# A two-layer graph kernel: f1 added by TensorE with selector matmuls, ELU's exponential bounded by a relu, and the order of the first batches rewritten

## The chip, the cores and the metric

One core of one Trainium2 chip. The metric is the device time in microseconds of one execution. A second number is the span of a profiled execution, from its first to its last instruction. The engines are named PE (TensorE), ACT (ScalarE), DVE (VectorE), POOL (GpSimd) and SP (SyncE).

## The reference

x is (16, 512, 128), adj (16, 512, 512) of 0 and 1. Two layers, each a residual on a layer norm with a relu:

```python
h = relu(layernorm(x))                    # layer 0, "GAT"
hw = h @ W;  f1 = hw @ a[:128];  f2 = hw @ a[128:]
e  = leaky_relu(f1[:, :, None] + f2[:, None, :], 0.2)
att = softmax(where(adj > 0, e, -9e15), axis=1)     # over i, for each j
x = x + elu(att @ hw)

h = relu(layernorm(x))                    # layer 1
e_k = leaky_relu((h * a_k) @ h.T, 0.2)              # k = 0..3
alpha = sigmoid(where(adj == k + 1, e_k, -max))
x = x + alpha @ h + bias
```

With adj of 0 and 1 only a0 counts in layer 1; the kernel sums up what exceeds 1 in `watch` and has a general branch behind a flag, which isn't taken.

## The kernel before

A batch is 512 rows, held as C = 4 chunks of 128 partitions. All of x (`rows`) and adj (`codes`, as bf16) stay in SBUF. Each engine has its own program; they meet at semaphores, and the order within each is written out by hand. The main loop of each engine runs over stages s from -1 to 31: in stage s batch t = s is in layer 0 and batch u = s - 16 in layer 1, while batches further on are prepared. `normalise` counts n from 0 to 31, batch n of layer 0 and then batch n - 16 of layer 1. With EARLY = 3 the first three batches are normalised by DVE (`normalise_early`), the others by POOL.

Layer 0, one batch b:
- DVE `moments` (L299) and `merge` (L310) give mean and variance, POOL `deviation` (L199 to L204) the reciprocal deviation by a power, POOL `normalise` (L216) xn; PE `rows_to_columns` (L633) transposes it, ACT `features` (L528) applies the relu to hT.
- PE `features` (L649) multiplies by W_ext, which is W with two more columns W a1 and 4 W a2: so h, f1 and 4 f2 come out together in two PSUM banks. They are shared by batches of the same parity; `features(b)` waits for hn of batch b - 2. DVE `features` (L335) copies the two columns to f_cols.
- DVE `penalty` (L323 in layer 0, L326 in layer 1) turns adj into 0 or -2^55, bf16.
- The argument of the softmax: POOL `arguments` (L228) adds f1 to three chunks of the penalty, ACT `last_sum` (L513) to the fourth, both to fp32 in `arg`. PE `arguments(b, c)` (L660) transposes column block c of all four chunks, 4 fp32 transposes, so that i lies along the free axis. Two PSUM banks are used in turn.
- ACT `arguments` (L505) takes relu(4(s + f2)), DVE `leaky` (L347) gives leaky and the maximum, ACT `exponentials` (L521) the exponential with its sum, DVE `scale_h` (L339, L342) divides h by the sums to hn, PE `weigh` (L671) multiplies. Weighing of batch t - 1 is done in stage t.
- ELU of batch t - 2 in stage t: ACT `outputs` (L533) takes exp(o) out of PSUM, DVE `add_relu` (L352) adds max(o, 0) to the rows, DVE `add_exp` (L358) adds min(exp(o), 1); the -1 is in the bias of the next layer (`rest`, L247).

Layer 1, one batch: PE products of split fp32r parts (L696) with the penalty added by bf16 matmuls against the identity (`penalise`, L679), ACT relu (L551), DVE sum (L383), ACT sigmoid (L558), PE `weigh1` (L711), DVE `result` (L391). The parts come from ACT `high` (L539), DVE `transposed_parts` (L368, L371) and POOL `high_low` (L237, L239); DVE `relu_rows` (L378) makes h2.

SP issues all loads of x at the start (with a wait for the ring of four), POOL those of adj.

Of the kernel before, what the change touches and what calls it, by code (L numbers as in the profile page):

```python
# [20 lines left out]
def build(nc, x, adj, W, a, a0, a1, a2, a3, bias, out):  # L21
# [4 lines left out]
    WIDE = D + 2  # L26
    RING = 4
    EARLY = 3
# [7 lines left out]
    with ExitStack() as ctx:  # L36
# [21 lines left out]
        minus_one = sb("minus_one", [P, 1])  # L58
        minus_half = sb("minus_half", [P, C])
# [11 lines left out]
        f_cols = sb("f_cols", [P, 2, C, 2])  # L71
        arg = sb("arg", [P, 2, C, N])
# [5 lines left out]
        hn = sb("hn", [P, C, D])  # L78
        oexp = sb("oexp", [P, N])
# [15 lines left out]

        def h_wide(b):
            first = 2 + 2 * (b % 2)
            return ps[:, first:first + 2, :].rearrange("p k (c e) -> p (k c) e", c=2)

        def totals(b):  # L100
            return h_wide(b)[:, :, WIDE:WIDE + 1].rearrange("p c o -> p (c o)")

        def out1(b):
            return ps[:, (4, O_BANK)[b % 2], :]

        def flat(t):
            return t.rearrange("p c d -> p (c d)")

        weights_in, params_in, consts, WT_ps, WT_sb, wa_ps, wide_sb, bias_sb, warmed = sems(
            "weights_in params_in consts WT_ps WT_sb wa_ps wide_sb bias_sb warmed")  # L110
# [4 lines left out]
        hT0, h_ps, f_sb, pen0, arg_sb, arg3_sb = sems("hT0 h_ps f_sb pen0 arg_sb arg3_sb")  # L115
        s_ps, relu0, leaky0, prob0, inv_sb, hn_sb, o_ps0, elu_exp, elu_sum, rows0 = sems(
            "s_ps relu0 leaky0 prob0 inv_sb hn_sb o_ps0 elu_exp elu_sum rows0")
# [13 lines left out]
        WEIGHTS, PARAMS, CONSTS = 3, 5, 6  # L131
# [46 lines left out]
        def _(pool):  # L178
            nc.gpsimd.memset(ident[:, :], 0.0).then_inc(consts, 1)
# [3 lines left out]
            pool.wait_ge(consts, 4)  # L183
# [5 lines left out]
            def load_adj(b):  # L189
                if b >= RING:  # L190
                    pool.wait_ge(adj_in[b % RING], 16 * (b // RING))
                pool.dma_start(codes[:, b, :, :], dram_batch(adj_rows, b)).then_inc(adj_in[b % RING], 16)

            def deviation(n):
                q = n % 2
                pool.wait_ge(mv, n + 1)
                if n >= 2:
# [3 lines left out]
                nc.gpsimd.tensor_scalar(less_mean[:, q, :], mean_var[:, q, :, 0], -1.0, 0.0,  # L201
                                        ALU.mult, ALU.add).then_inc(lm, 1)
# [4 lines left out]
            def normalise(n):  # L207
                q = n % 2
                pool.wait_ge(rstd_sb, n + 1)
                pool.wait_ge(lm, n + 1)  # L210
# [9 lines left out]
            def arguments(b):  # L220

                q = b % 2
                pool.wait_ge(pen0, b + 1)
                pool.wait_ge(f_sb, b + 1)
                if b >= 2:
                    pool.wait_ge(s_ps, C * (b - 1))
# [14 lines left out]

            def rest(b):
# [8 lines left out]
            load_adj(0)  # L251
            for n in range(EARLY):
                deviation(n)
                load_adj(n + 1)
            for s in range(-1, 2 * B):
                t, u = s, s - B
                if has(t + 1):
                    arguments(t + 1)
                if EARLY <= s + 3 < 2 * B:
                    normalise(s + 3)  # L260
                if s + 5 < B:
                    load_adj(s + 5)
                if has(u + 2):
                    high_low(u + 2)
                if s + 4 < 2 * B:
                    deviation(s + 4)
# [23 lines left out]
        def _(dve):  # L290
# [126 lines left out]
            for s in range(-1, 2 * B):  # L417
                t, u = s, s - B
                n = s + 4
                if s == -1:  # L420
                    normalise_early(2)
# [373 lines left out]
```

## Time and profile before

| | us |
|---|---|
| median of 3 runs (280.27 to 282.7) | 280.39 |
| the profiled execution, its own time | 281.49 |
| its span | 279.7 |
| PE busy | 248.3 |
| ACT busy | 218.6 |
| DVE busy | 214.2 |
| POOL busy | 208.9 |

The span is what the trace shows; 1.8 us of the execution lie around it. Mean granted TensorE clock 0.984 (1 is 2.4 GHz, 0.5 is 1.2 GHz). Busy time of an engine counts instructions in flight; matmuls overlap, so the time from one start to the next tells more of them than their length.

### The profile page before, as it was taken

To read this page: it belongs to the slowest core of one execution; us is meant where nothing else is said; L and a number is where in the kernel's file an instruction comes from. 1 tells how busy PE (TensorE), PEld (TensorE's weight loads), DVE (VectorE), ACT (ScalarE), POOL (GpSimd) and SP (SyncE) were. 2 spreads that over 40 slices of the span, in tenths; PEclk is the share of its full clock that TensorE was granted. 3 is DMA by queue.
4 is the path that set the end of the run, shared out by engine and by line. 5 is a ranking of instruction groups with operands and counts; after the bars stand their busy time and mean duration, and the time that the engine had idled before them with its cause. 6 is when DMAs were issued, how large, how long until landed. Compare 5 with 4: busy or idle time off the path is not lost.

```text
span 279.7 us, 6026 instructions
## 1 busy us (share of the span) xinstructions
PE 248.3 (89%) x1989; PEld 221.4 (79%) x1989; DVE 214.2 (77%) x609; ACT 218.6 (78%) x387; POOL 208.9 (75%) x336
## 2 busy tenths in 40 slices
PE   0627799999999999998889899999999999999991
PEld 0526799999999999998667788888888888888880
DVE  2746569999999999999957887887978878766431
ACT  2127689999999999999817998888888888888880
POOL 4487659999999998887771799788797987874110
PEclk9999599999999999999999999999999999999998
DMA  5999952555454544000000001111111001111121
GB/s 139 233 230 236 230 80 24 80 66 76 71 78 73 74 78 70 2 5 0 0 2 0 2 0 40 40 39 40 37 40 37 24 17 40 39 40 37 39 77 40
DMA packets 26529, 17.32 MB, mean 62 GB/s; under 512 B 1665, under 2 KB 26497, under 8 KB 26497
## 3 DMA queue, kind: packets, MB, share of 16 engines
q0 software_dynamic: 8448, 8.39, 20.1%
q1 hardware_dynamic: 17616, 8.46, 10.9%
q8 instruction: 17, 0.28, 0.4%
q10 hardware_dynamic: 432, 0.07, 0.2%
q14 instruction: 16, 0.12, 0.2%
HBM read 21.11 MB, written 4.19 MB: 90 GB/s over the span
## 4 chain that ended last, share of the span: by engine, by line
PE 53%; ACT 22%; DVE 11%; issue 7%; POOL 2%; DMA 1%; ACTq 0%; DVEq 0%; POOLq 0%
PE ps L711 21%; PE ps L696 16%; ACT prob L521 9%; ACT logit L505 7%; PE ps L679 5%; PE ps L671 4%; DVE hn L342 4%; PE ps L633 3%; PE ps L660 3%; ACT arg L513 2%; PE ps L649 2%; ACT hT L528 2%; DVE stats L299 1%; DMA rows<-in_x_dram 1%; POOL rstd L204 1%
## 5 line engine op out<-in xcount | busy, mean ns | idle before, releaser
L216 POOL TENSOR_SCALAR xn<-rows,less_mean,rstd 128x128 f32<-128x128 f32 x116 | 67.2, 591 | 0.2
L711 PE MATMUL ps<-h,prob 128*128 128x128 f32 x512 | 60.0, 275 | 1.6 <-ACT prob L558 1.0
L383 DVE TENSOR_TENSOR logit<-ps,logit 128x1024 f32<-128x1024 f32 x32 | 39.1, 1224 | 28.6 <-ACT logit L551 28.6
L671 PE MATMUL ps<-hn,prob 128*128 128x128 f32 x512 | 60.8, 277 | 0.0
L696 PE MATMUL ps<-h_parts,ah_parts 128*128 128x512 f32 x192 | 60.1, 421 | 0.2 <-DVE hn L342 0.2
L711 PEld LDWEIGHTS ps<-h,prob 128*128 128x128 f32 x512 | 58.4, 192 | 1.9 <-issue 1.9
L671 PEld LDWEIGHTS ps<-hn,prob 128*128 128x128 f32 x512 | 59.1, 194 | 0.4 <-issue 0.4
L551 ACT ACTIVATE logit<-ps 128x1024 f32<-128x1024 f32 x32 | 32.7, 1024 | 23.1 <-PE ps L679 23.1
L505 ACT ACTIVATE logit<-ps,f_cols 128x512 f32<-128x512 f32 x64 | 41.0, 692 | 10.6 <-PE ps L660 10.5
L347 DVE CUSTOM_DVE_ANT_0 logit<-ps,logit 128x512 f32<-128x512 f32 x64 | 42.4, 679 | 7.7 <-ACT logit L505 7.6
L521 ACT ACTIVATE prob<-logit,neg_top 128x512 f32<-128x512 f32 x64 | 45.1, 736 | 1.6 <-DVE neg_top L347 1.6
L660 PE MATMUL ps<-ident,arg 128*128 128x128 f32 x256 | 36.0, 287 | 7.7 <-POOL arg L228 5.6
L228 POOL TENSOR_SCALAR arg<-pen,f_cols 128x512 f32<-128x512 bf16 x48 | 32.8, 696 | 13.0 <-issue 7.9
L660 PEld LDWEIGHTS ps<-ident,arg 128*128 128x128 f32 x256 | 31.2, 149 | 8.8 <-POOL arg L228 6.0
L544 ACT ACTIVATE codes<-codes,minus_one 128x1024 bf16<-128x1024 bf16 x32 | 36.4, 1147 | 0.0
L696 PEld LDWEIGHTS ps<-h_parts,ah_parts 128*128 128x128 f32 x192 | 31.4, 190 | 3.0 <-issue 0.4
L204 POOL TENSOR_TENSOR rstd<-var_eps,minus_half 128x4 f32<-128x4 f32 x32 | 32.7, 1022 | 0.0
L558 ACT ACTIVATE prob<-logit 128x1024 f32<-128x1024 f32 x32 | 32.0, 1051 | 0.0
L299 DVE BATCH_NORM_STATS2 stats<-rows 128x6 f32<-128x128 f32 x128 | 27.6, 278 | 4.3 <-DMA rows<-in_x_dram 4.3
L679 PEld LDWEIGHTS ps<-ident_bf,pen 128*128 128x128 bf16 x256 | 14.5, 98 | 17.4 <-issue 17.4
L237 POOL CAST ah_parts<-ahT 128x512 fp32r<-128x512 f32 x16 | 9.8, 610 | 24.5 <-DVE ahT L368 24.5
L247 POOL TENSOR_TENSOR base<-rows,bias_less 128x512 f32<-128x512 f32 x16 | 20.5, 1279 | 9.4 <-DVE res L391 9.4
(55 smaller groups left out, 340.8 us busy)
## 6 DMA issues: line engine op xcount, KB each, us to landing
codes<-in_adj_dram POOLq DMA_DIRECT2D x16, 512.0 KB, 5.9
rows<-in_x_dram SPq DMA_DIRECT2D x16, 256.0 KB, 7.0
out_dram<-res SPq DMA_DIRECT2D x16, 256.0 KB, 2.2
W_ext<-in_L_gnn_W_dram ACTq DMA_DIRECT2D x1, 64.0 KB, 2.6
gate<-in_L_gnn_a_dram SPq DMA_DIRECT2D x4, 0.5 KB, 6.1
bias_rows<-in_L_gnn_bias_dram SPq DMA_DIRECT2D x1, 64.0 KB, 6.3
a_cols<-in_L_gnn_a_dram ACTq DMA_DIRECT2D x2, 0.5 KB, 3.8
```

The costliest lines, as they stand in the source:

```text
L204: nc.gpsimd.tensor_tensor(rstd[:, q, :], var_eps[:, q, :], minus_half[:, :], ALU.pow).then_inc(rstd_sb, 1)
L216: last = nc.gpsimd.tensor_scalar(xn[:, q, c, :], rows[:, n % B, c, :], less_mean[:, q, c:c + 1], rstd[:, q, c:c + 1], ALU.add, ALU.mult)
L228: last = nc.gpsimd.tensor_scalar(arg[:, q, c, :], pen[:, q, c, :], f_cols[:, q, c, 0:1], 1.0, ALU.add, ALU.mult)
L347: nc.vector.tensor_tensor_reduce(logit[:, c, :], ps[:, c % 2, :], logit[:, c, :], -SLOPE, 3.0e38, ALU.add, ALU.min, neg_top[:, c:c + 1]).t ...
L383: nc.vector.tensor_tensor(logit[:, two, :], ps[:, two, :], logit[:, two, :], ALU.add).then_inc(leaky1, 1)
L505: nc.scalar.activation(logit[:, c, :], ps[:, c % 2, :], ACT.Relu, bias=f_cols[:, b % 2, c, 1:2], scale=4.0).then_inc(relu0, 1)
L521: nc.scalar.activation(prob[:, b % 2, c, :], logit[:, c, :], ACT.Exp, bias=neg_top[:, c:c + 1], scale=-1.0, accum_out=totals(b)[:, c:c + 1 ...
L544: nc.scalar.activation(codes[:, b, two, :], codes[:, b, two, :], ACT.Relu, bias=minus_one[:, 0:1], accum_out=excess[:, 2 * b + half:2 * b ...
L660: last = nc.tensor.transpose(ps[:, c % 2, ci * P:(ci + 1) * P], arg[:, b % 2, ci, c * P:(c + 1) * P], ident[:, :])
L671: last = nc.tensor.matmul(psO[:, ci * D:(ci + 1) * D], prob[:, b % 2, c, ci * P:(ci + 1) * P], hn[:, c, :], start=(c == ci == 0), stop=(c ...
L696: nc.tensor.matmul(ps[:, c, :], ah_parts[:, q, left, c * P:(c + 1) * P], h_parts[:, q, right, :], start=(left == right == 0), stop=False, ...
L711: last = nc.tensor.matmul(out1(b)[:, ci * D:(ci + 1) * D], prob[:, b % 2, c, ci * P:(ci + 1) * P], h2[:, b % 4, c, :], start=(c == ci == 0 ...
```

## The change

- f1 by PE: `arguments(b, c)` on PE now does, for each chunk ci, a bf16 matmul of the penalty block against the bf16 identity and a second that adds f1: its weights are `pick[:, ci, :]` (128 x 128, ones in three rows), its moving operand `f_rows` (128 x 128, bf16). f_rows holds f1 as three bf16 parts, row by row: DVE copies f1 and f2 to f_cols, POOL `remainders` subtracts the upper halves twice, PE `feature_rows` transposes the upper halves (one matmul), DVE `feature_rows` copies them out. `arg`, POOL `arguments` and ACT `last_sum` go.
- ELU: ACT `outputs` takes relu(-o) out of PSUM to `o_less`; `output_exps`, later in the stage, takes exp(-o_less), which is at most 1; `add_exp` moves to POOL as a plain sum. PE's `weigh` waits for `outputs` rather than for the exponential.
- Start: EARLY is 2; adj of batch 0 is loaded first; DVE and PE do features(0) and its rows ahead of the loop; PE issues `turn_over` matmuls on a zero tile at several places; SP's loads of x from batch 4 on wait for moments.
- Order: DVE's penalty goes behind scale_h, transposed_parts and relu_rows of the passage elsewhere, moments one batch ahead in layer 1; ACT's `high` behind the watches in layer 1; PE does both products of a batch one after the other.

```diff
-    EARLY = 3
+    EARLY = 2
...
+            def load_adj(b):
+            load_adj(0)
             nc.gpsimd.memset(ident[:, :], 0.0).then_inc(consts, 1)
...
-                for c in range(C - 1):
-                    last = nc.gpsimd.tensor_scalar(arg[:, q, c, :], pen[:, q, c, :], f_cols[:, q, c, 0:1], 1.0,
-                                                   ALU.add, ALU.mult)
-                last.then_inc(arg_sb, 1)
+            def remainders(b):
+                pool.wait_ge(f_sb, b + 1)
+                nc.gpsimd.tensor_tensor(f_cols[:, b % 2, 2, :], f_cols[:, b % 2, 0, :], upper(b % 2, 0),
+                                        ALU.subtract).then_inc(r1_sb, 1)
+                pool.wait_ge(r1_sb, b + 1)
+                nc.gpsimd.tensor_tensor(f_cols[:, b % 2, 3, :], f_cols[:, b % 2, 2, :], upper(b % 2, 2),
+                                        ALU.subtract).then_inc(r2_sb, 1)
...
+            def add_exp(b):
+                pool.wait_ge(elu_sum, b + 1)
+                pool.wait_ge(elu_exp, b + 1)
+                nc.gpsimd.tensor_tensor(flat(rows[:, b, :, :]), oexp[:, :], flat(rows[:, b, :, :]),
+                                        ALU.add).then_inc(rows0, 1)
...
+            make_pick()
+            load_adj(1)
+            deviation(0)
+            deviation(1)
+            remainders(0)
+            deviation(2)
+            load_adj(2)
+            load_adj(3)
...
+            def feature_rows(b):                       # DVE
+                dve.wait_ge(fT_ps, b + 1)
+                if b >= 2:
+                    dve.wait_ge(s_ps, C * (b - 1))
+                nc.vector.tensor_copy(f_rows[:, b % 2, :], f_rows_ps(b)).then_inc(fT_sb, 1)
...
+            features(0)                                # DVE, ahead of its loop
+            normalise_early(1)
+            feature_rows(0)
+            penalty(0)
...
+                if has(t + 1) and t >= 0:              # DVE, in its loop
+                    feature_rows(t + 1)
+                if u == -1:
+                    transposed_parts(1)
+                if t in (0, 1):
+                    penalty(t + 1)
+                if has(t):
+                    scale_h(t)
...
+                if 0 < s < B - 1:
+                    penalty(s + 2)
...
+                nc.scalar.activation(o_less[:, :], psO, ACT.Relu, scale=-1.0).then_inc(o_neg, 1)
...
+                nc.scalar.activation(oexp[:, :], o_less[:, :], ACT.Exp, scale=-1.0).then_inc(elu_exp, 1)
...
+            pe.wait_ge(idle_sb, 1)                     # PE
+            turn_over(44)
...
                 for ci in range(C):
-                    last = nc.tensor.transpose(ps[:, c % 2, ci * P:(ci + 1) * P], arg[:, b % 2, ci, c * P:(c + 1) * P],
-                                               ident[:, :])
+                    at = ps[:, c % 2, ci * P:(ci + 1) * P]
+                    nc.tensor.matmul(at, pen[:, b % 2, ci, c * P:(c + 1) * P], ident_bf[:, :], start=ci == 0, stop=False,
+                                     skip_group_check=True)
+                    last = nc.tensor.matmul(at, pick[:, ci, :], f_rows[:, b % 2, :], start=False, stop=ci == C - 1,
+                                            skip_group_check=True)
...
                 if has(t - 1):
+                    for c in range(C - 1):
+                        weigh(t - 1, c)
+                if has(t + 1) and t >= 0:
+                    feature_rows(t + 1)
+                if has(t - 1):
+                    weigh(t - 1, C - 1)
```

## Rows read from the trace of the kernel before

**Rows 1.** The page, part 1: busy us, share of the span, instructions.

```profile
PE 248.3 (89%) x1989; PEld 221.4 (79%) x1989; DVE 214.2 (77%) x609; ACT 218.6 (78%) x387; POOL 208.9 (75%) x336
```

**Rows 2.** Stretches of 10 us: length, busy us of each engine, clock, DMA, GB/s.

```profile
50.00:60.00 10.00, 9.75 (x88) 9.54 (x88) 9.26 (x29) 9.41 (x23) 9.59 (x17) 1.00 0.44 70
...
170.00:180.00 10.00, 10.00 (x84) 8.47 (x84) 7.96 (x17) 8.04 (x11) 7.96 (x14) 1.00 0.10 29
```

**Rows 3.** PE in one period of layer 0: start us, us until the last ends.

```profile
73.92 1.04 PE L660 MATMUL ps<-ident,arg 128*128 128x128 f32 x8
75.22 1.13 PE L649 MATMUL ps<-W_ext,hT 128*128 128x130 f32 x8 [0.26 <-DVE hn L342]
...
76.62 1.04 PE L660 MATMUL ps<-ident,arg 128*128 128x128 f32 x8
77.50 3.74 PE L671 MATMUL ps<-hn,prob 128*128 128x128 f32 x32
81.07 1.04 PE L660 MATMUL ps<-ident,arg 128*128 128x128 f32 x8
```

**Rows 4.** ACT in the same period.

```profile
74.56 1.26 ACT L505 ACTIVATE logit<-ps,f_cols 128x512 f32<-128x512 f32 x2 [0.42 <-PE ps L660]
75.71 0.60 ACT L533 ACTIVATE oexp<-ps 128x512 f32<-128x512 f32 x1
...
78.50 0.75 ACT L513 ACTIVATE arg<-pen,f_cols 128x512 f32<-128x512 bf16 x1
...
81.11 0.16 ACT L521 ACTIVATION_READ_ACCUMULATOR prob<-logit,neg_top 128x1 f32 x1
81.71 1.26 ACT L505 ACTIVATE logit<-ps,f_cols 128x512 f32<-128x512 f32 x2 [0.44 <-PE ps L660]
```

**Rows 5.** DVE in the same period.

```profile
74.38 0.69 DVE L342 TENSOR_TENSOR hn<-ps,inv_total 128x512 f32<-128x512 f32 x1
...
79.06 0.78 DVE L358 SCALAR_TENSOR_TENSOR rows<-oexp,rows 128x512 f32<-128x512 f32 x1
...
80.36 0.77 DVE L323 TENSOR_SCALAR pen<-codes 128x2048 bf16<-128x2048 bf16 x1
```

**Rows 6.** Groups of instructions on POOL: busy us, mean ns, idle before.

```profile
L216 POOL TENSOR_SCALAR xn<-rows,less_mean,rstd 128x128 f32<-128x128 f32 x116 | 67.2, 591 | 0.2
...
L247 POOL TENSOR_TENSOR base<-rows,bias_less 128x512 f32<-128x512 f32 x16 | 20.5, 1279 | 9.4 <-DVE res L391 9.4
...
L199 POOL TENSOR_SCALAR var_eps<-mean_var 128x4 f32<-128x4 f32 x32 | 7.0, 219 | 8.6 <-DVE mean_var L310 6.0
```

**Rows 7.** The bf16 matmuls of layer 1: PE's time line, and their weight loads' group.

```profile
183.17 0.40 PE L679 MATMUL ps<-ident_bf,pen 128*128 128x128 bf16 x4
183.38 0.93 PE L696 MATMUL ps<-h_parts,ah_parts 128*128 128x512 f32 x3
...
L679 PEld LDWEIGHTS ps<-ident_bf,pen 128*128 128x128 bf16 x256 | 14.5, 98 | 17.4 <-issue 17.4
```

**Rows 8.** The start on DVE, PE and ACT, from their time lines.

```profile
15.20 1.11 DVE L399 TENSOR_SCALAR xn<-rows,mean_var,rstd 128x128 f32<-128x128 f32 x4 [1.59 <-POOL rstd L204]
...
28.83 0.69 DVE L342 TENSOR_TENSOR hn<-ps,inv_total 128x512 f32<-128x512 f32 x1
...
45.81 0.69 DVE L342 TENSOR_TENSOR hn<-ps,inv_total 128x512 f32<-128x512 f32 x1
...
19.10 1.97 PE L660 MATMUL ps<-ident,arg 128*128 128x128 f32 x8 [5.60 <-POOL arg L228]
...
20.25 0.69 ACT L505 ACTIVATE logit<-ps,f_cols 128x512 f32<-128x512 f32 x1 [3.04 <-PE ps L660]
```

**Rows 9.** A stretch of 1 us at the start, columns as in rows 2.

```profile
28.00:29.00 1.00, 0.00 (x0) 0.00 (x0) 0.35 (x2) 1.00 (x3) 0.92 (x3) 0.70 1.02 257
```

**Rows 10.** The passage between the layers, DVE and PE.

```profile
140.77 0.69 DVE L342 TENSOR_TENSOR hn<-ps,inv_total 128x512 f32<-128x512 f32 x1
...
155.08 3.81 PE L711 MATMUL ps<-h,prob 128*128 128x128 f32 x32 [1.00 <-ACT prob L558]
```

More of the change, by code:

```diff
@@ L58, in build @@
         minus_one = sb("minus_one", [P, 1])
+        picks = sb("picks", [P, C], BF16)
+        pick = sb("pick", [P, C, P], BF16)
+        idle = sb("idle", [P, P], BF16)
         minus_half = sb("minus_half", [P, C])
@@ L401, in normalise_early @@
                 last.then_inc(xn_sb, 1)
+            nc.vector.memset(idle[:, :], 0.0).then_inc(idle_sb, 1)
+            nc.vector.memset(f_cols[:, :, :, :], 0.0).then_inc(blank, 1)
             moments(0)
@@ L424, in _ @@
                     leaky(t, 1)
-                if has(t + 1):
-                    features(t + 1)
+                if u in (0, 1):
+                    relu_rows(u + 2)
                 if has(t - 2):
                     add_relu(t - 2)
-                if has(t - 2) and t >= B:
-                    add_exp(t - 2)
+                if has(t + 1) and t >= 0:
+                    features(t + 1)
+                if u == 0:
+                    penalty(s + 1)
+                if s <= B:
+                    for n in due(s, 4):
+                        if n != B + 4:
+                            moments(n)
+                if u == 0:
+                    merge(s + 4)
+                    merge(s + 5)
+                if u == -2:
+                    transposed_parts(0)
+                if has(t):
+                    leaky(t, 2)
+                    leaky(t, 3)
+                if s < B:
+                    merge(s + 4)
+                if has(t + 1) and t >= 0:
[4 more added lines that the diff above has]
+                    penalty(t + 1)
+                if has(t):
+                    scale_h(t)
+                if u == -1:
+                    moments(s + 5)
+                if u in (-2, -1):
+                    relu_rows(u + 2)
+                if 0 < s < B - 1:
+                    penalty(s + 2)
                 if has(u):
@@ L573, in _ @@
                     arguments(t, 1)
-                if has(t - 2) and t <= B:
+                if has(t - 2):
                     outputs(t - 2)
@@ L582, in _ @@
                     arguments(t, 3)
-                if has(t + 1):
-                    last_sum(t + 1)
-                if has(t):
-                    exponentials(t, 1)
+                    for c in range(1, C):
+                        exponentials(t, c)
+                if t == 0:
+                    act.wait_ge(bias_sb, 1)
                 if has(u):
@@ L602, in _ @@
                     watch(u, 0)
+                if u >= 0 and u != 1 and has(u + 2):
+                    high(u + 2)
                 if has(u):
@@ L623, in _, with turn_over @@
         def _(pe):
+            def turn_over(count, bank=5):
+                for _ in range(count):
+                    nc.tensor.matmul(ps[:, bank, 0:P], idle[:, :], idle[:, :], start=True, stop=True, skip_group_check=True)
+            pe.wait_ge(idle_sb, 1)
+            turn_over(44)
             pe.wait_ge(weights_in, 16 * WEIGHTS)
```

232 lines of the change are left out of this document (130 added, 102 removed).

## The prediction

> **What bounds the kernel now.** I read the page's busy shares first, then stretches of 10 us, then one period of each layer engine by engine, and last the start and the passage between the layers, because these last two don't repeat. The shares [rows 1] give TensorE 89% and three others 75 to 78%: no verdict. The stretches [rows 2] split the run in three. In layer 1 (from about 158 us) PE is busy 10.00 of 10 us: it alone is the bound. In layer 0 no engine is: PE 9.75, ACT 9.41, DVE 9.26, POOL 9.59. In the first 40 us PE is often idle or slow.
>
> Layer 0's period: PE's 8 argument transposes start at 73.92 and again at 81.07 [rows 3]: 7.14 us. PE's own work is 6.71: features and the four transposes of xn take 1.40 (75.22 to 76.62), eight argument transposes 0.87 (to 77.50), weighing 3.57 (to 81.07), and the eight at 73.92 again 0.87; the rest is a wait of 0.26 for hn and a drain. ACT's own work is also 6.71, from the first argument at 74.56 to the end of the last exponential at 81.27; then it idles 0.44 for PE [rows 4]. So the period is a loop over both. It runs two periods: hn of one batch ends at 75.07, PE goes through its 5.84 and the next block of arguments, ACT's relu starts at 81.71, ACT works 6.71, DVE needs 0.94 to the end of hn [rows 4, 5]. From 75.07 to 89.36 that is 14.29, twice 7.145.
>
> **Part 1: f1 on PE.** Removed per batch: 16 fp32 transposes (4 in 0.435), the three POOL sums (2.02 us), ACT's last_sum (at 78.50, 0.61 until the next exponential starts) [rows 3, 4]. Added: 32 bf16 matmuls, one more for fT, two tiny POOL subtractions (0.2 each with 0.08 between, as the small ones of the deviation [rows 6]: 0.55), and a DVE copy of 128 columns out of PSUM (0.29 for the like copy at the start, taken as 0.25). The bf16 price is the one that decides. In layer 1 four instructions of the same kind (weights pen, moving ident_bf) start at 183.17 and the next product at 183.38 [rows 7]: 0.0525 each. 33 of them are 1.73, against 16 x 0.109 = 1.74. PE gains nothing and loses nothing: 6.70. The bounds: 0.0525, and the 98 ns that one weight load of this kind takes [rows 7], if loads in a long run don't overlap (they do in the run of four). I take the lower, from the same instruction.
>
> The page TensorE: Matmul & The Clock Gate (the Trainium skill, section Back-to-back issue gap) gives about 81 ns for a sustained pair of load and matmul at 128 columns. The run of four here shows 52.5 ns, but no run of eight. By the page PE would need 33 x 0.081 = 2.67 and the period would be an estimated 7.6 us.
>
> The gain in this loop is therefore ACT's 0.61, once per two periods: (14.29 - 0.61 + 0.06)/2 = 6.87. I add 0.06 for add_relu, which PE's weighing waits for and which now starts later on DVE: 6.93, or 0.21 less than now.
>
> **Part 2: ELU.** ACT's exponential out of PSUM (0.48 from start to start, 75.71 to 76.19) becomes a relu of the same size in the same place, and the exponential from SBUF comes behind the last exponential of the stage, 0.61 like the other SBUF pass. ACT: 6.71 - 0.61 + 0.61 = 6.71. It lies in the time in which ACT now waits for PE (0.44) and in which the loop above gives PE its turn. DVE loses add_exp (0.78 long, 0.70 until the next starts [rows 5]). POOL gains it at 1.28, like `rest` [rows 6]. POOL per period: remainders 0.55, normalise 2.53, add_exp 1.33, deviation 1.45, load_adj 0.91 = 6.77, under 6.93. Its bounds: normalise takes 0.44 a chunk at 25.20, with DVE quiet, 0.59 in the mean and 0.65 in this period [rows 6], and add_exp may be stretched alike (1.28 to 1.9); at 1.9 POOL needs 7.4 and is the bound, a loss of 0.25 a period. All `rest` and all subtractions in layer 1 stay at 1.28 beside a busy DVE, so I take 1.28.
>
> Waits that are new: DVE's feature_rows waits for PE's fT, and scale_h, the head of the loop, is queued behind it. PE comes to fT 2.7 us after it starts to weigh, some 0.5 before ACT's last exponential ends; the copy is over by then (slack about 0.3). POOL's add_exp waits for the late exponential, and deviation, load_adj and remainders are queued behind it; PE needs the remainders only about 1.4 us after they end. DVE's penalty (0.77 [rows 5]) moves from ahead of scale_h to behind it, ahead of leaky 0: leaky 0 then starts 1.54 us after the last exponential, done at 2.26, and ACT with its late exponential wants it at 2.27. Even: no cost, but no slack either. 11 intervals from hn(2) to hn(13), 0.21 each: **2.3 us**; bounds -3 (the loop at 7.4) and +4.6 (ACT's bare 6.71).
>
> **Part 3: the start.** PE could start the first arguments only at 19.10, since POOL's sums began at 16.58, since the copy of f_cols stood in DVE's order behind normalise_early(2), which waited for rstd until 15.20 [rows 8]. features(0) had been issued at 10.29, with a cold clock: 8 instructions in 2.10 against 1.13 warm [rows 3]. After: load_adj(0) goes first and shares the DMA engines with x(0), which landed at 4.26; cost between 0 and 1.5, I take 1.0. With stats at 5.3, W_ext and xn(0) are there at 9.2, PE (kept turning) transposes 0.6, hT 0.6, features 1.1, f_cols 11.8, remainders 12.5, xn(1) on DVE to 12.9, f_rows 13.2, penalty 13.9, arguments, relu at 14.5 instead of 20.25 [rows 8]. Then xn(2) is POOL's: deviation(2) to 14.0, two load_adj of 0.9 (both now ahead of normalise(2)), normalise 1.7 to 2.5, to 18.0; hT(2) waits for it on ACT, with arguments 2 and 3 behind it. 18.4 + 0.5 + 1.15 + 2.1 is 22.1, hn(0) 22.3 instead of 28.83. hn(1) follows after 6.7 (now 9.65, with a clock of 0.50 from 28.4 to 35.2: its features took 2.07), hn(2) after 7.1 (now 7.33). That is 36.1 instead of 45.81 [rows 8]. The turn-over matmuls fill waits only; but behind the last 16 of them PE has about 3 us without work until pen(1), and the trace shows the clock fall to 0.50 at 28.4 behind such a thin stretch (PE busy 0.23, 0.33 and 0.74 in the three us before, nothing in the next [rows 9]). Bounds 0 and 3; I take 1.5. The start gives 45.8 - 36.1 - 1.5 = **8.2 us**, between 5 and 10.5. If the cover of the turn-over matmuls is gone (operands arrive while they run), 16 of them cost 0.9 once.
>
> **Part 4: the passage.** hn(14) comes 8.47 and hn(15) 7.92 after the one before (124.38, 132.85, 140.77 [rows 10]), because DVE does transposed_parts and relu_rows (1.6) ahead of scale_h. After, DVE has between two hn: penalty 0.68, leaky 2.43, add_relu 0.60, moments 0.80, transposed_parts 1.27, merge 0.30, copies 0.33, hn with its reciprocal 0.8: 7.2, and the same without the copies but with relu_rows for the next. That saves 8.47 + 7.92 - 14.4, or 2.0, of which 0.4 is the 0.21 of part 1. Between the first product (141.61) and the first weigh1 (155.08) lie 13.47 us [rows 10]; PE's work there is 3.96 + 3.57 + 3.96 + 0.43 = 11.9 (now the sigmoid is late, since the exponential and `high` wait for all of batch 15's weighing, and so are relu_rows and the transposes). After, both products of a batch stand together and ACT reaches the sigmoid some 10.5 us after the first product. That is 1.5 more. Together 3.5; bounds 0 and 4.5; I take **3.0**, as an order rewritten at so many places leaves some wait.
>
> **Layer 1 in its steady part** keeps 7.92 a batch: PE's instructions are the same. `high` stands behind the two watches, transposed_parts behind it on DVE; by the stage's rows DVE is through 11.0 us after the products start and is wanted again at 11.2, so it stays hidden. Bounds 0 and -0.2 x 13.
>
> **Sum.** 8.2 + 2.3 + 3.0 = 13.5 of a span of 279.7, whose own time is 281.49: 268.0. The median of the runs shown is 280.39, 1.1 below that execution, so 266.9, and I say 267.
>
> **Rivals.**
> (a) The loop of layer 0 doesn't get shorter: POOL, or the DVE chain scale_h, penalty, leaky 0, exponential 0, sets 7.15 or more. For it: four engines within 0.2 us of each other. Against it: the sums above all stay below 6.93. Result: 267 + 2.3 = 269.3, with POOL at 7.4 272.5.
> (b) The start gives less: the clock falls twice and x(0), x(1) come 1.5 late; and the passage gives nothing. 267 + 3.2 + 3.0 = 273. For it: DMA engines are saturated from 3 us on; against: PE keeps turning.
> (c) The slower one: the bf16 pairs run at their load time of 98 ns. 33 x 0.098 = 3.23, PE per batch 8.2, period 8.2 where it was 7.14: +1.06 x 13 = 13.8 against 8.2 + 3.0 saved: 283. It turns slower from a period of 8.0, a spacing of 0.09. For it: only runs of four are seen; against: these four.
> (d) Layer 1 gets a wait per stage of 0.3 from the new order: +4, 271.
>
> The page's 81 ns would give, as an estimate, 267 + 13 x 0.7, or 276; its chance lies in that of (c).
>
> **How the numbers follow.** Forecast (263 to 271, (a) without POOL included) 0.62; (a) with POOL or (d), 270 to 273, 0.14; (b) 0.12; (c) with a spacing between 0.0525 and 0.098, 275 to 284, 0.08; better than 263 (ACT's bare 6.71 and a full start and passage: 280.4 - 10.5 - 4.6 - 4.5 = 260.8) 0.04. The range 261 to 273.5 leaves out (c) and part of (b). What a measurement of this kernel can tell from no change is about 1%, 2.8 us: faster 0.90, same 0.05, slower 0.05.
>
> **What would show it.** First relu on ACT at about 14.5, hn(0) near 22, hn(2) near 36; hn to hn 6.9 in layer 0; four pen and four pick matmuls in 0.44; POOL at 97% or more in layer 0; the first weigh1 some 13 us earlier than now (142 instead of 155); 7.92 in layer 1. I am wrong if the period stays at 7.1 or above, if bf16 pairs are further than 0.06 apart, or if the granted clock is 0.5 for more than 7 us behind the start.

## The result and the profile after

The changed kernel is slower: 286.33 us in the median of 4 runs against 280.33 us in 4 runs of the kernel before, a ratio of 1.020 (95% interval 1.015 to 1.026, which is clear of no change and leaves open whether the loss is above or below 2%). The forecast was 267, with a range to 273.5. The profiled execution took 286.3 us with a span of 284.6, so the span grew by 4.9 where the sum had it shrink by 13.5. The difference to account for is 18.4 us. Runs over 1.5% above the fastest of their kernel (two of four in experiments 9 and 11, one each in 1 and 6) are taken for a slower state of the chip, and no difference in time is read off them.

The page's first part and four stretches of 10 us of the changed kernel, to be held against [rows 1] and [rows 2]:

```profile
PE 262.5 (92%) x2385; PEld 231.7 (81%) x2385; DVE 216.5 (76%) x607; ACT 220.4 (77%) x389; POOL 195.3 (69%) x343
```

```profile
50.00:60.00 10.00, 9.80 (x104) 8.94 (x102) 8.56 (x33) 9.14 (x21) 8.23 (x17) 1.00 0.51 84
...
130.00:140.00 10.00, 7.66 (x67) 7.12 (x67) 8.82 (x31) 8.14 (x20) 6.99 (x11) 0.83 0.00 0
...
160.00:170.00 10.00, 7.84 (x51) 6.40 (x50) 6.05 (x17) 9.96 (x14) 9.66 (x14) 0.84 0.01 2
170.00:180.00 10.00, 10.00 (x81) 8.69 (x81) 7.97 (x19) 8.01 (x13) 6.33 (x10) 0.98 0.10 29
```

POOL fell from 9.59 to 8.23 of 10 us in layer 0 and ACT from 9.41 to 9.14 while the period grew: these engines are not what is full. Where the time went is read off the starts of hn on DVE (the third, that is batch 2, hn(13) and the last of layer 0) and of the first weighings of layer 1 on PE:

```profile
39.80 0.69 DVE L413 TENSOR_TENSOR hn<-ps,inv_total 128x512 f32<-128x512 f32 x1 [0.50 <-PE ps L776]
...
123.41 0.69 DVE L413 TENSOR_TENSOR hn<-ps,inv_total 128x512 f32<-128x512 f32 x1 [0.64 <-PE ps L776]
...
141.33 0.69 DVE L413 TENSOR_TENSOR hn<-ps,inv_total 128x512 f32<-128x512 f32 x1 [2.04 <-PE ps L776]
```

```profile
156.18 3.74 PE L816 MATMUL ps<-h,prob 128*128 128x128 f32 x32
...
166.43 5.43 PE L816 MATMUL ps<-h,prob 128*128 128x128 f32 x32 [2.16 <-issue]
176.05 3.74 PE L816 MATMUL ps<-h,prob 128*128 128x128 f32 x32
```

| stretch | before | after | moved | forecast |
|---|---|---|---|---|
| start to hn(2) | 45.81 | 39.80 | -6.0 | -8.2 |
| hn(2) to hn(13), 11 periods | 78.57 (7.14 each) | 83.61 (7.60) | +5.0 | -2.3 |
| hn(13) to the first weighing of layer 1 | 30.70 | 32.77 | +2.1 | -3.0 |
| first to third weighing of layer 1 | 15.90 | 19.87 | +4.0 | 0 |
| the rest | 108.72 | 108.55 | -0.2 | 0 |

Before, hn(2) is in [rows 8] and the first weighing in [rows 10]; hn(13) and the third weighing are these:

```profile
124.38 0.69 DVE L342 TENSOR_TENSOR hn<-ps,inv_total 128x512 f32<-128x512 f32 x1
...
170.98 3.74 PE L711 MATMUL ps<-h,prob 128*128 128x128 f32 x32
```

Three of the five terms missed by 4 to 7 us each, the start by 2.

**One period of layer 0 after**, engine by engine, beside [rows 3 to 6]. PE first: the arguments, the features, the transposes of xn and the weighing with fT inside it.

```profile
77.64 0.22 PE L763 MATMUL ps<-ident_bf,pen 128*128 128x128 bf16 x1
77.69 0.22 PE L765 MATMUL ps<-f_rows,pick 128*128 128x128 bf16 x1
...
78.47 0.22 PE L765 MATMUL ps<-f_rows,pick 128*128 128x128 bf16 x1
78.75 1.13 PE L745 MATMUL ps<-W_ext,hT 128*128 128x130 f32 x8
79.71 0.60 PE L729 MATMUL ps<-ident,xn 128*128 128x128 f32 x4
...
81.46 2.92 PE L776 MATMUL ps<-hn,prob 128*128 128x128 f32 x24
84.22 0.22 PE L751 MATMUL ps<-ident_bf,f_cols 128*128 128x128 bf16 x1
...
85.22 0.22 PE L763 MATMUL ps<-ident_bf,pen 128*128 128x128 bf16 x1
```

Sixteen bf16 instructions start between 77.64 and 78.47, 0.055 apart, 0.89 in all: the price taken from the run of four in [rows 7] holds for sixteen. By the 81 ns of the Trainium skill's page TensorE: Matmul & The Clock Gate (section Back-to-back issue gap) these would have taken an estimated 1.30 us; the trace does not agree.

Now POOL, DVE and ACT around the same moment. On POOL add_exp (L285), on DVE hn, the penalty (L386) and the first leaky (L419), on ACT ELU's exponential (L623), the relus of the arguments (L598) and exponential 0 (L606):

```profile
85.26 1.27 POOL L285 TENSOR_TENSOR rows<-oexp,rows 128x512 f32<-128x512 f32 x1 [1.39 <-ACT oexp L623]
```

```profile
85.49 0.69 DVE L413 TENSOR_TENSOR hn<-ps,inv_total 128x512 f32<-128x512 f32 x1 [0.64 <-PE ps L776]
86.10 0.98 DVE L386 TENSOR_SCALAR pen<-codes 128x2048 bf16<-128x2048 bf16 x1
87.00 0.68 DVE L419 CUSTOM_DVE_ANT_0 logit<-ps,logit 128x512 f32<-128x512 f32 x1
```

```profile
84.46 0.66 ACT L623 ACTIVATE oexp<-o_less 128x512 f32<-128x512 f32 x1
85.87 1.26 ACT L598 ACTIVATE logit<-ps,f_cols 128x512 f32<-128x512 f32 x2 [0.76 <-PE ps L765]
...
87.72 0.72 ACT L606 ACTIVATE prob<-logit,neg_top 128x512 f32<-128x512 f32 x1
```

The penalty takes 0.98 us where it took 0.77 in [rows 5] and takes 0.68 at its shortest in this trace. It is ready to go at 86.10, add_exp holds on until 86.53, and leaky 0 starts 0.47 later. From this a loop can be followed that closes in one period: add_exp starts 77.67, ends 78.94; penalty gone and leaky 0 at 79.42 (+0.48); exponential 0 at 80.14 (+0.72); ACT then works without a break to the end of its list (+4.32) and starts ELU's exponential at 84.46; add_exp at 85.26 (+0.80). 1.27 + 0.48 + 0.72 + 4.32 + 0.80 = 7.59, and hn to hn is 7.585. DVE shows no wait in it: the time in which the penalty stands still is part of its own duration.

### The profile page after: what moved, and what is told of

Same layout as the page of the kernel before. It is cut to its first block, busy times and chain, and to the rows that moved or that the text cites. A ratio compares the mean times of both kernels' runs of the same rounds, so it can differ in the third digit from the quotient of the medians.

```text
span 284.6 us, 6837 instructions
## 1 busy us (share of the span) xinstructions
PE 262.5 (92%) x2385; PEld 231.7 (81%) x2385; DVE 216.5 (76%) x607; ACT 220.4 (77%) x389; POOL 195.3 (69%) x343
## 4 chain that ended last, share of the span: by engine, by line
PE 81%; DVE 5%; issue 4%; DMA 3%; POOL 3%; ACT 2%; SPq 0%; DVEq 0%; POOLq 0%; ACTq 0%
PE ps L816 21%; PE ps L776 19%; PE ps L801 16%; PE ps L763 6%; PE ps L745 5%; PE ps L784 5%; PE ps L765 5%; PE ps L729 4%; DMA rows<-in_x_dram 3%; POOL xn L259 1%; DVE logit L419 1%; DVE stats L362 1%; POOL codes L209 1%; DVE pen L386 1%; DVE hn L413 1%
## 5 line engine op out<-in xcount | busy, mean ns | idle before, releaser
L776 PE MATMUL ps<-hn,prob 128*128 128x128 f32 x512 | 64.1, 283 | 1.0
L816 PE MATMUL ps<-h,prob 128*128 128x128 f32 x512 | 61.7, 280 | 2.7 <-issue 2.7
L776 PEld LDWEIGHTS ps<-hn,prob 128*128 128x128 f32 x512 | 61.1, 196 | 3.2 <-issue 3.0
L816 PEld LDWEIGHTS ps<-h,prob 128*128 128x128 f32 x512 | 60.0, 196 | 3.1 <-issue 3.1
L259 POOL TENSOR_SCALAR xn<-rows,less_mean,rstd 128x128 f32<-128x128 f32 x120 | 52.7, 452 | 1.5 <-DVE h L444 1.1
L606 ACT ACTIVATE prob<-logit,neg_top 128x512 f32<-128x512 f32 x64 | 44.7, 731 | 6.2 <-DVE neg_top L419 5.1
L598 ACT ACTIVATE logit<-ps,f_cols 128x512 f32<-128x512 f32 x64 | 40.4, 683 | 11.7 <-PE ps L765 10.6
L419 DVE CUSTOM_DVE_ANT_0 logit<-ps,logit 128x512 f32<-128x512 f32 x64 | 41.3, 680 | 3.2 <-ACT logit L598 3.0
L763 PE MATMUL ps<-ident_bf,pen 128*128 128x128 bf16 x256 | 34.6, 223 | 7.4 <-DVE neg_top L419 4.6
L285 POOL TENSOR_TENSOR rows<-oexp,rows 128x512 f32<-128x512 f32 x16 | 20.3, 1270 | 20.8 <-ACT oexp L623 20.8
L765 PE MATMUL ps<-f_rows,pick 128*128 128x128 bf16 x256 | 34.3, 222 | 0.0
L763 PEld LDWEIGHTS ps<-ident_bf,pen 128*128 128x128 bf16 x256 | 24.6, 99 | 11.5 <-DVE neg_top L419 7.5
L784 PEld LDWEIGHTS ps<-ident_bf,pen 128*128 128x128 bf16 x256 | 14.4, 98 | 17.7 <-issue 17.7
```

The lines of the kernel that those rows point to most:

```text
L259: last = nc.gpsimd.tensor_scalar(xn[:, q, c, :], rows[:, n % B, c, :], less_mean[:, q, c:c + 1], rstd[:, q, c:c + 1], ALU.add, ALU.mult)
L419: nc.vector.tensor_tensor_reduce(logit[:, c, :], ps[:, c % 2, :], logit[:, c, :], -SLOPE, 3.0e38, ALU.add, ALU.min, neg_top[:, c:c + 1]).t ...
L598: nc.scalar.activation(logit[:, c, :], ps[:, c % 2, :], ACT.Relu, bias=f_cols[:, b % 2, 1, c:c + 1], scale=4.0).then_inc(relu0, 1)
L606: nc.scalar.activation(prob[:, b % 2, c, :], logit[:, c, :], ACT.Exp, bias=neg_top[:, c:c + 1], scale=-1.0, accum_out=totals(b)[:, c // 2, ...
L763: nc.tensor.matmul(at, pen[:, b % 2, ci, c * P:(c + 1) * P], ident_bf[:, :], start=ci == 0, stop=False, skip_group_check=True)
L765: last = nc.tensor.matmul(at, pick[:, ci, :], f_rows[:, b % 2, :], start=False, stop=ci == C - 1, skip_group_check=True)
```

## The experiments

Unless the text says otherwise, an edit is made to the changed kernel. Each time is given with its ratio to the kernel before, which ran beside it. Experiments 8 to 11 ran on another chip than 7 (the kernel before took 280.98 us beside them and 280.08 beside 7), so that their times compare with 7's by the ratios. "hn to hn" is the period of layer 0.

**1. Is it the single hn buffer?** DVE waits 0.64 for PE ahead of each hn, which overwrites what the last weighing reads. That wait is the one a profile names, so it was the first theory.

```
-hn = sb("hn", [P, C, D])            # scale_h(b) waits for weigh(b - 1, 3)
+hn = sb("hn", [P, 2, C, D])         # scale_h(b) waits for weigh(b - 2, 3)
```

> The changed kernel with two hn buffers, so scale_h of batch t waits for the weighing of batch t-2 and not of t-1; the penalty stays behind scale_h. Theory A: hn no longer waits for PE (9.5 us of such waits go), starts some 0.6 us earlier against the end of weighing, leaky and add_relu with it, and hn to hn falls to about 7.1 us, where PE's own work (3.76 weighing, 1.8 arguments, 1.4 features and transposes) fills the period. Rival B, POOL or ACT sets the period: it stays at 7.58.

Measured: 285.97 us, ratio 1.020 (1.015 to 1.026), hn to hn 7.58: unchanged. DVE and POOL of this kernel:

```profile
84.40 0.69 DVE L414 TENSOR_TENSOR hn<-ps,inv_total 128x512 f32<-128x512 f32 x1
85.01 1.59 DVE L386 TENSOR_SCALAR pen<-codes 128x2048 bf16<-128x2048 bf16 x1
86.52 0.68 DVE L420 CUSTOM_DVE_ANT_0 logit<-ps,logit 128x512 f32<-128x512 f32 x1
```

```profile
84.78 1.27 POOL L285 TENSOR_TENSOR rows<-oexp,rows 128x512 f32<-128x512 f32 x1 [1.39 <-ACT oexp L624]
```

The wait ahead of hn is gone and hn starts earlier beside add_exp; the penalty then takes 1.59 and ends where it ended before, 0.5 us behind the end of add_exp (86.05). Nothing is won. This theory fell, and the row pointed to the next one: the penalty makes next to no progress while POOL's add_exp runs.

**2. Take the penalty out of the way of add_exp.** It goes in front of the copies of the features, where DVE had 0.80 of idle time.

```
-                if 0 < s < B - 1:      # behind scale_h
-                    penalty(s + 2)
+                if 0 < s < B - 1:      # ahead of feature_rows and scale_h
+                    penalty(s + 2)
```

Penalty(2) of stage 1 moves with it, ahead of penalty(3), since PE counts the penalties in their order.

> The changed kernel with DVE's layer 0 penalty back ahead of feature_rows and scale_h from stage 1 on. The run with two hn buffers let hn start earlier and left the period at 7.58, because the penalty behind hn then took 1.58 instead of 0.98 us and ended at the same time: 0.6 after POOL's add_exp. Theory F, a loop over three engines: ACT's last exponential, the late ELU exponential (0.66), POOL's add_exp (1.27), during which DVE's penalty doesn't proceed, the penalty's 0.65, leaky 0, ACT's rest of the stage. With the penalty ahead, the loop is cut: hn to hn 7.1 to 7.25 (then PE's own loop with the single hn), the penalty takes 0.65 to 0.75, 11 periods give 4 us. Theory A, the single hn buffer alone, gives 7.2 as well but is at odds with the run before. Rival B, PE full with the new matmuls: 7.5 or more.

Measured: 278.44 us, ratio 0.994 (0.989 to 0.999), 7.9 less than the changed kernel. hn to hn 7.18.

```profile
82.69 0.69 DVE L413 TENSOR_TENSOR hn<-ps,inv_total 128x512 f32<-128x512 f32 x1 [0.49 <-PE ps L778]
...
88.13 0.66 DVE L386 TENSOR_SCALAR pen<-codes 128x2048 bf16<-128x2048 bf16 x1
```

The penalty is back at 0.66, and the period lies in the expected 7.1 to 7.25. But the two engines still meet: in its new place the penalty comes while POOL normalises, and now POOL's instruction is the longer one.

```profile
86.79 2.32 POOL L259 TENSOR_SCALAR xn<-rows,less_mean,rstd 128x128 f32<-128x128 f32 x4
```

These four took 1.74 in the changed kernel. POOL still waits 0.72 for ACT ahead of its next add_exp, so here the collision costs nothing: it has moved to an engine with time to spare. Eleven periods of 0.40 are 4.4 us of the 8.9 that the span lost (284.6 to 275.7). Most of the rest, some 3.3, goes with the granted clock: this execution has one stretch at 0.50, the changed kernel's had three (below).

**3. The other way round: leave the penalty where it is and take add_exp away from it.** ELU's exponential goes ahead of the relus of arguments 2 and 3, behind exponential 0 and hT.

```
                 if has(t + 2):
                     features(t + 2)
+                if has(t - 2) and t <= B - 1:
+                    output_exps(t - 2)
```

> The changed kernel with the penalty left behind scale_h, but ACT's ELU exponential taken behind exponential 0 and hT instead of behind exponential 3, so that POOL's add_exp runs in the middle of the stage, beside other work of DVE. Theory F: the penalty no longer meets add_exp, takes 0.7 to 0.8, and hn to hn falls to 7.1 to 7.3, with the penalty's place unchanged. If the penalty's place alone costs (leaky late), the period stays at 7.5 or more. If bn_stats, leaky or add_relu are held up by add_exp instead, their durations show it.

Measured: 278.76 us, ratio 0.995 (0.990 to 0.999), hn to hn 7.29. POOL and DVE:

```profile
81.28 1.28 POOL L285 TENSOR_TENSOR rows<-oexp,rows 128x512 f32<-128x512 f32 x1
```

```profile
83.72 0.68 DVE L386 TENSOR_SCALAR pen<-codes 128x2048 bf16<-128x2048 bf16 x1
```

add_exp is over a microsecond before the penalty begins, which takes 0.68 in the place that the change gave it. So of the 0.40 a period that experiment 2 wins, 0.29 is won with the penalty's place kept, and 0.11 (7.29 - 7.18) is left for the place. This split takes it that moving ACT's exponential neither costs nor gains by itself, which no run shows apart. Two edits that share nothing but this pair of instructions both end most of the loss.

**4. The place alone, in the kernel before.** There add_exp is DVE's, so nothing long of POOL's can stand beside the penalty.

```
-                if s + 2 < 2 * B:
+                if s + 2 < 2 * B and (s < 1 or s >= B):
                     penalty(s + 2)
 ...
                 if has(t):
                     scale_h(t)
+                if 1 <= s < B:
+                    penalty(s + 2)
```

> The kernel before, with nothing changed but DVE's penalty behind scale_h from stage 1 on in layer 0. POOL has no add_exp there. If the place alone costs, hn to hn rises from 7.14 to 7.5; by theory F it rises by at most 0.2 (leaky 0 then starts about 1.5 us after the last exponential and ACT, which waits 0.44 for PE, wants it about 0.15 earlier), since POOL has only its small instructions and the load there. Should the small ones hold the penalty up as well, its duration is 1 us or more and the period 7.4.

Measured: 284.01 us, ratio 1.014 (1.010 to 1.019), hn to hn 7.43 where it was 7.14: 0.28, more than the 0.2 expected, and more than the 0.11 of experiment 3, whose loop is another one. The prediction's "even: no cost" is wrong here too, by half of the penalty's 0.6. That fits the loop of two periods that the prediction found in this kernel (0.6 added once in 14.29 us is 0.3 a period); that this loop is the cause is argued, not tested. Of POOL's small instructions one meets the penalty, and this time POOL is the one that waits:

```profile
75.21 0.68 DVE L323 TENSOR_SCALAR pen<-codes 128x2048 bf16<-128x2048 bf16 x1
```

```profile
75.23 0.72 POOL L201 TENSOR_SCALAR less_mean<-mean_var 128x4 f32<-128x4 f32 x1
```

An instruction of 0.20 takes 0.72, to the end of the penalty. In the rows of these experiments the one that begins first keeps going, and the other stands.

**5. The passage, POOL's order.** After the last batch of layer 0, POOL did high_low(2) of layer 1 ahead of add_exp(14) and normalise(19), and waited 5.96 us for its operand. POOL and PE of the changed kernel:

```profile
150.36 0.61 POOL L276 CAST ah_parts<-ahT 128x512 fp32r<-128x512 f32 x1 [5.96 <-DVE ahT L434]
...
152.62 1.28 POOL L285 TENSOR_TENSOR rows<-oexp,rows 128x512 f32<-128x512 f32 x1
153.90 1.74 POOL L259 TENSOR_SCALAR xn<-rows,less_mean,rstd 128x128 f32<-128x128 f32 x4
```

```profile
155.69 0.66 PE L729 MATMUL ps<-ident,xn 128*128 128x128 f32 x4 [1.83 <-POOL xn L259]
```

```
-                if u >= 0 and has(u + 2):
+                if u > 0 and has(u + 2):
                     high_low(u + 2)
 ...
                 if s == B:
                     normalise(s + 3)
+                    high_low(2)
```

> The changed kernel with POOL's high_low(2) in stage 16 put behind add_exp(14) and normalise(19) instead of ahead of them. Theory D: POOL's 6 us wait for ahT(2) in stage 16 holds back xn(19), and so PE's transposes (1.8 us of wait), ACT's high(3) and products' relu. Then the transposes of xn(19) start at the end of the products of batch 1, the second weigh1 comes 2 to 3 us earlier against the first product (now 24.3 us behind it), and the span falls by as much. Rival E, the passage is held by ACT's two additional table loads (1.28 each) in the stage after: the second weigh1 moves by less than 1 us.

Measured: 284.36 us, ratio 1.013 (1.009 to 1.018). From the first product (140.61; it was 142.17) to the first weighing 11.96 us where it was 14.01: 2.05 us. The prediction had reckoned 11.9 of PE's work for this stretch, so this one edit takes out the wait that its estimate lacked. Layer 0 is untouched (7.58).

**6. The passage, ACT's tables.** In the changed kernel ELU's exponential of batch 15 comes behind the first sigmoid of layer 1. ACT's table loads there:

```profile
149.53 1.28 ACT L648 ACT_TABLE_LOAD   x1
...
158.82 1.28 ACT L623 ACT_TABLE_LOAD   x1
...
163.03 1.28 ACT L648 ACT_TABLE_LOAD   x1
```

Before, there is one (at 151.64). The two added ones are 2.56 us of ACT, on the way to the second weighing. The edit comes on top of experiment 5:

```
-                if has(t - 2):
+                if has(t - 2) and t <= B:
                     output_exps(t - 2)      # and outputs(t - 2) likewise
 ...
+                if u == 0:                  # ahead of the first sigmoids
+                    outputs(B - 1)
+                    output_exps(B - 1)
```

> As the run with POOL's order mended, and besides ACT takes ELU's relu and exponential of batch 15 in stage 16, ahead of the first sigmoid, so that no exponential follows a sigmoid. Expected by both D and E: one table load of the sigmoid instead of sigmoid, exponential and sigmoid, 2.57 us less on ACT in stage 17. If E holds, the second weigh1 comes 2 us earlier than in the run with POOL's order alone; if only D holds, within 0.5 us of it. The first weigh1 may come later, since the first sigmoid now waits for all of batch 15's weighing, by less than 0.5.

Measured: 282.15 us in 10 runs, ratio 1.003 (1.001 to 1.006). The first and second weighing of experiment 5, then of this one:

```profile
152.57 3.74 PE L817 MATMUL ps<-h,prob 128*128 128x128 f32 x32
162.82 3.81 PE L817 MATMUL ps<-h,prob 128*128 128x128 f32 x32 [2.16 <-issue]
```

```profile
154.96 3.81 PE L820 MATMUL ps<-h,prob 128*128 128x128 f32 x32 [0.42 <-ACT prob L649]
162.96 3.74 PE L820 MATMUL ps<-h,prob 128*128 128x128 f32 x32
```

10.25 became 8.00, at the cost of 0.57 ahead of the first weighing (12.53 from the first product, against 11.96; under 0.5 was expected): 1.7 us net, where 2 were expected. That it starts later in absolute time goes with the clock: this profile had a stretch at 0.50 in the passage, that of experiment 5 had none, with the same instructions up to there.

**7. All together**: the edits of 1, 2, 5 and 6.

> The changed kernel with the penalty ahead of scale_h, two hn buffers, POOL's high_low(2) behind normalise(19), and ELU's exponential of batch 15 ahead of the first sigmoid. Theory F with D and E: hn to hn 7.05, where PE's own work fills the period (0.05 to 0.15 below the run with the penalty alone); the second weigh1 20.5 us after the first product; the start as in the changed kernel. Span 274 to 276 without a clock stretch in the passage, so 2% below the kernel before. If the single hn buffer was no part of it, the period equals that of the run with the penalty alone.

Measured: 273.07 us (272.74 to 274.02), ratio 0.975 (0.971 to 0.979). hn(2) at 38.72, hn to hn 7.18, first weighing at 146.50, second 154.50. Two of its expectations missed: the period is 7.18 and not 7.05, and the span 271.0, below the 274 to 276 expected. The second buffer of hn adds nothing beside the penalty's move (7.18 with and without it). This is the version of these that was steadiest over its runs, 7.0 us below the kernel before on the same chip (280.08) and 13.3 below the change as it was made.

**8. What holds 7.18?** PE's own work in a period, from the rows above, is 2 x 0.89 + 1.41 + 3.76 = 6.95. What is left is a wait for relu and add_relu: PE may weigh only when DVE has read the last output out of its bank, and DVE does that behind leaky 0 and 1. The edit puts ELU's relu (ACT) and add_relu (DVE) ahead of these:

```
+                if has(t - 2) and t < B:
+                    add_relu(t - 2)
                 if has(t):
                     leaky(t, 0)
                     leaky(t, 1)
-                if has(t - 2):
+                if has(t - 2) and t >= B:
                     add_relu(t - 2)       # ACT: outputs(t - 2) ahead of arguments(t, 0)
```

> The kernel with all four repairs, and ELU's relu (ACT) and its sum of the positive part (DVE) taken ahead of arguments 0 and 1 and of leaky 0 and 1 in layer 0. Two hn buffers changed nothing beside the penalty's place (7.18 in both), so what holds 7.18 is theory K: a loop of one period, PE weighing 3.76, arguments 0, ACT relu, leaky 0, leaky 1, add_relu, and only then the next weighing, as the output bank is single. ACT idles 0.56 and DVE 0.87 just ahead of them, where both operations fit. Then hn to hn falls to 6.95 to 7.05, PE's own work. If PE's own work is the bound already, it stays at 7.18.

Measured: 273.29 us, ratio 0.974 (0.967 to 0.980); in the profile hn to hn is 7.03, PE is busy for 10.00 of the 10 us from 60 on, and the passage comes 0.7 us earlier although hn(2) came 1.0 later:

```profile
53.75 0.69 DVE L415 TENSOR_TENSOR hn<-ps,inv_total 128x512 f32<-128x512 f32 x1
60.78 0.69 DVE L415 TENSOR_TENSOR hn<-ps,inv_total 128x512 f32<-128x512 f32 x1
```

7.03 is PE's own work now. The 1.6 us that the period gives is not told apart from nothing in the medians (273.29 against 273.07).

**9. The start: one load later.** In the changed kernel x(3) lands late, behind the loads of adj, and DVE stands in front of leaky 0 for it. On top of experiment 7:

```
-            load_adj(1)
             deviation(0)
             deviation(1)
+            load_adj(1)
```

> The kernel with all four repairs (the run e5_all), and POOL's load of adj 1 behind deviation(1) instead of ahead of deviation(0). Theory G: x(3) is late (DVE waits 2.7 us for it ahead of leaky 0 of the first batch) because two loads of adj now go ahead of it; with one of them later x(3) is there in time, the first weights go on at once, and hn(0) comes at 21.5 to 22.3 instead of 23.3, hn(2) 1 to 2 us earlier. Rival: adj 1 itself is then late and DVE's second penalty waits, so hn(1) doesn't move.

Measured: 275.6 us, ratio 0.980 (0.975 to 0.986). In the profile hn(0) is at 22.07 instead of 23.33 and hn(2) at 37.59 instead of 38.72, and its span is 0.9 shorter than that of experiment 7. Its four runs took 271.74, 274.87, 276.34 and 276.56 us, and the first two lie on both sides of experiment 7's 273.07. The late x(3) is shown by the profile, a gain in time is not.

**10. The start: without the turn-over matmuls.** On top of experiment 7:

```
-                for _ in range(count):
+                for _ in range(0):
```

> The kernel with all four repairs, without any of the turn-over matmuls. Theory H: they hold the granted clock at 1.0 through the start; without them PE runs at 0.5 until layer 0 is full, hn(0) comes 1 to 2 us later and hn(2) 2 to 4 us later than 38.7. Rival I: the start's gain is all in the order of DVE and POOL, and PE's few instructions there are hidden: hn(2) moves by less than 0.7.

Measured: 276.27 us, ratio 0.982 (0.977 to 0.987), 3.2 more than with them, or 2.0 by the two ratios, whose intervals just meet. hn(2) is at 40.73 instead of 38.72. The stretch from 20 to 30 us, of this kernel and of experiment 7:

```profile
20.00:30.00 10.00, 6.31 (x50) 6.03 (x48) 5.66 (x21) 6.85 (x15) 7.97 (x16) 0.66 1.13 205
```

```profile
20.00:30.00 10.00, 7.13 (x67) 6.75 (x64) 7.06 (x30) 7.98 (x18) 8.01 (x17) 0.83 1.08 190
```

The mean clock in it is 0.66 without them and 0.83 with them. They are worth 2.0 us at hn(2) and don't keep the clock up everywhere.

**11. Experiments 7, 8 and 9 in one kernel.**

> All repairs, the later load of adj 1, and ELU's relu first: the two gains add, so the span is that of e5_all less 1.5 (start) less 2 (11 periods of 0.18): 267 to 269.

Measured: 274.72 us, ratio 0.978 (0.971 to 0.985). Its profiled execution has the shortest span of all, 267.8 (269.5 us with what lies around it), hn(2) at 37.15 and 7.03 to hn(13); the expectation was 267 to 269. The other runs took 273.33, 276.11 and 276.18. So the steps add up in the profiled execution, and a gain in time over experiment 7 is not shown.

## Why the prediction was wrong

**The step that failed** is in part 2: the penalty "leaky 0 then starts 1.54 us after the last exponential, done at 2.26, and ACT with its late exponential wants it at 2.27. Even: no cost, but no slack either", together with "I take 1.28" for add_exp on POOL. The sum priced add_exp's effect on POOL and the penalty's effect on DVE, each alone, and never laid the two beside each other in time. The same late exponential releases add_exp at the moment at which the penalty's turn comes. Measured: the penalty takes 0.98 (1.59 with nothing in front of it), the period is 7.585 (7.60 in the mean of the eleven) instead of 6.93, 7.3 us over 11 periods. Moving one or the other instruction gives 7.18 or 7.29 (experiments 2 and 3), so 0.3 to 0.4 of these 0.67 a period are the collision; the rest is that 6.93 itself was out of reach (below). The bound "add_exp may be stretched alike (1.28 to 1.9)" looked at one side only: add_exp stays at 1.27 in every row and its neighbour is the one stretched. Rows of before had the hint on both sides: normalise at 0.44 with DVE quiet and at 0.59 beside it [rows 6], and the penalty at 0.77 [rows 5], of which 0.68 is its own.

Rival (a) named this chain ("scale_h, penalty, leaky 0, exponential 0") and was the right one for layer 0. Its price, 7.15 to 7.4, was too low by 0.2 to 0.4 because it lacked add_exp in the chain, and its 272.5 us at most leaves the passage and the start unexplained.

**PE's work, part 1.** The spacing of the bf16 matmuls was right (0.055 for 0.0525) and rival (c) fell. The period of 7.6 that the prediction estimated from the 81 ns of the Trainium skill's page TensorE: Matmul & The Clock Gate (section Back-to-back issue gap) lies next to the 7.585 measured by coincidence, as the pairs are 0.055 apart. The loop's own floor was too low: 6.95 in blocks and 7.03 in the kernel where PE never waits, where the forecast had 6.70; the weighing with fT inside is 3.76 instead of 3.57. And once the collision is gone a loop over add_relu holds 7.18 (experiment 8), which the forecast had priced at 0.06. So with the collision gone layer 0 still gives nothing: 79.01 us from hn(2) to hn(13) in experiment 7, against 78.57 before. Only experiment 8's order gives something: 77.32.

**Part 3, the start.** First relu at 14.32 (14.5 foreseen), hn(0) 24.02 (22.3), hn(2) 39.80 (36.1 and 1.5 for the clock). DVE and PE of the changed kernel, and PE's 1 us stretches there:

```profile
16.28 0.87 DVE L362 BATCH_NORM_STATS2 stats<-rows 128x6 f32<-128x128 f32 x4 [2.69 <-DMA rows<-in_x_dram]
...
17.58 0.66 DVE L419 CUSTOM_DVE_ANT_0 logit<-ps,logit 128x512 f32<-128x512 f32 x1
```

```profile
23.65 0.29 PE L763 MATMUL ps<-ident_bf,pen 128*128 128x128 bf16 x1 [2.73 <-DVE pen L386]
```

```profile
22.00:23.00 1.00, 0.00 (x0) 0.00 (x0) 1.00 (x8) 1.00 (x5) 1.00 (x3) 1.00 0.71 162
23.00:24.00 1.00, 0.35 (x4) 0.35 (x5) 0.78 (x2) 0.77 (x4) 1.00 (x2) 0.76 0.70 109
24.00:25.00 1.00, 1.00 (x12) 1.00 (x10) 0.69 (x1) 0.23 (x1) 0.83 (x4) 0.50 1.22 199
```

Leaky 0 was ready from about 15 us and starts at 17.58, behind the statistics of x(3), which the sum had forgotten in DVE's order; experiment 9 puts this at 1.1 to 1.3 us. The fall of the clock was foreseen in place and size: PE stands 2.7 us ahead of pen(1), then runs at 0.50 of full speed, 1.2 GHz, to 26.9.

**Part 4, the passage.** For an order that "leaves some wait" the forecast took 0.5 us off its 3.5. It left 2.05 on POOL (experiment 5) and 1.7 by two table loads (experiment 6); the forecast looked at waits there and not at which functions ACT alternates between. With both put right, from hn(13) to the third weighing takes 44.70 (experiment 7) where it took 46.60: a gain of 1.9, of the 3.0 foreseen. The other 3.3 us of the changed kernel are two stretches at 0.50 clock, in the weighings of batch 14 (5.44 instead of 3.8) and at 166.43 (5.43, in the rows at the top). Experiment 2's profile has neither, with the same order in the passage: PE stands 2.17 us ahead of the same weighing there, and the clock stays at 1.00. So these belong to the execution as much as to the change.

**What held**: the price of the bf16 pairs, ACT's work in a period (7.58 less its wait of 0.76, or 6.82, for 6.71), the first relu, layer 1's 7.93 a batch. In layer 1 the collision is there too (the penalty takes 1.48 beside POOL, where it took 0.68 to 0.88) and costs nothing, since PE is the bound.

**The sum as it was**: -8.2 was -6.0; -2.3 was +5.0; -3.0 was +2.1; layer 1's 0 was +4.0 at its first two weighings. With the remedies (experiment 7) it is -7.1 (start), +0.4 (layer 0), -1.9 (passage), 8.6 in all, and the span fell by 8.7.

## What to carry to other kernels

When work moves from DVE to POOL, list what DVE does in the same microsecond, and look for the instruction that the same event releases: the two can hold each other up, and the one that waits shows it as a longer duration, not as idle time. Compare an instruction's shortest duration with its usual one before a wait is believed to be the cause. Where a phase changes to another function on ACT, check that no straggler of the old phase comes behind the first of the new.

## What the runs showed of the hardware

**DVE and POOL hold each other up whole.** DVE's tensor_scalar over 128x2048 bf16 takes 0.66 to 0.68 at its shortest, 0.98 when POOL's 128x512 addition has 0.43 left, and 1.59 when it has 1.04 left; the addition stays at 1.27. When DVE came first, POOL's 128x4 instruction took 0.72 for 0.20 (experiment 4). The Trainium skill, page SBUF — State Buffer, section "SBUF: two separate sides", says that DVE and GpSimd share a pair of ports as an exclusive lock held for a whole instruction, and that the other one fully blocks; it names DVE instructions in a 2-port mode or with two SBUF inputs. Which mode the penalty runs in, no row shows. The durations agree with such a lock: the penalty's 0.98 and 1.59 are the addition's remainder of 0.43 and 1.04, each plus 0.55, and POOL's 0.72 reaches to within 0.06 of the penalty's end (75.89). Reading out of PSUM beside it, hn starts 0.23 us after add_exp and stays at 0.69.

**Two more table loads of 1.28 us** come with one exponential between two sigmoids: three loads where the kernel before has one.

**The clock.** In three places of the changed kernel PE stood 2.2 to 2.7 us, and the granted clock then lay at 0.50 for some 3.4 us, which cost about 1.7 each. Kernels that differ in nothing up to that point have such a stretch in one profile and not in another. A span of 267.8 us was seen, and a median below 273 was not.
